# Three sets of PE transposes replaced by transposing transfers in a gated-slot-attention layer, with a later output projection and a residual that accumulates in a transfer

**Profiler page.** How to read it: one execution, slowest core, us unless ns; L and a number is a source line. 1 busy time by engine, 2 the same in 40 slices (tenths; PEclk the granted TensorE clock), 3 DMA queues, 4 the chain that set the end, 5 groups by cost and what they waited for, 6 DMA issues and landing times.

```text
span 1075.0 us, 21512 instructions; the slowest of 8 cores (1073.0 to 1075.0 us)
## 1 busy us (share of the span) xinstructions
PE 966.3 (90%) x7648; PEld 652.3 (61%) x7648; DVE 600.9 (56%) x1293; ACT 484.5 (45%) x945; POOL 208.9 (19%) x172
## 2 busy tenths in 40 slices
PE   0663699999999999999999999999999999999984
PEld 0533366767576666767576666767576676757552
DVE  2311474757466574757566475847557465847453
ACT  1222254455545454554545454554545444554522
POOL 2011102122131303122131302122131202113030
PEclk9978799999999999999999999999999999999996
DMA  9999304040221304030121304031120304011020
GB/s 150 180 164 205 48 1 129 2 124 6 59 71 39 91 1 128 2 110 20 50 80 31 99 1 129 1 90 40 41 89 13 116 2 128 2 50 41 1 89 40
DMA packets 33895, 71.51 MB, mean 67 GB/s; under 512 B 10992, under 2 KB 12272, under 8 KB 33792
## 3 DMA queue, kind: packets, MB, share of 16 engines
q1 hardware_dynamic: 25472, 54.94, 17.1%
q0 software_dynamic: 8320, 15.20, 9.5%
HBM read 68.53 MB, written 16.81 MB: 79 GB/s over the span
## 4 chain that ended last, share of the span: by engine, by line
PE 76%; issue 7%; DVE 7%; DMA 6%; ACT 3%; POOL 1%; DVEq 0%; SPq 0%; ACTq 0%; POOLq 0%
PE pD L327 38%; PE pD L315 27%; DMA wkt_sb<-wkt 3%; DVE o_bf L728 2%; DVE Pt L636 2%; ACT L999 2%; PE pT L518 2%; DMA lamrow<-lam 2%; PE pO L500 1%; PE pO L503 1%; PE pT L531 1%; PE pT L412 1%; DVE tmp L795 1%; DMA lbc<-lamrow 1%; PE pL L440 1%
## 5 line engine op out<-in xcount | busy, mean ns | idle before, releaser
L327 PE MATMUL pD<-wv_sb,xnT 128*128 128x512 bf16 x512 | 124.5, 388 | 5.7 <-DMA wv_sb<-wv 5.7
L267 POOL TENSOR_SCALAR xn_bf<-xb,negm,lnr 128x1024 bf16<-128x1024 f32 x32 | 53.6, 1681 | 382.1 <-ACT lnr L908 382.0
L315 PE MATMUL pD<-xnT,wk_sb 128*128 128x256 bf16 x1024 | 119.6, 274 | 4.7 <-DMA wk_sb<-wk 4.7
L315 PE MATMUL pD<-xnT,wq_sb 128*128 128x256 bf16 x1024 | 121.9, 274 | 1.7 <-DMA wq_sb<-wq 1.7
L315 PE MATMUL pD<-xk,wkt_sb 128*128 128x256 bf16 x1024 | 119.8, 273 | 3.7 <-DMA wkt_sb<-wkt 3.7
L327 PE MATMUL pD<-wrt_sb,xr 128*128 128x512 bf16 x512 | 115.0, 383 | 7.6 <-DMA wrt_sb<-wrt 7.6
L327 PE MATMUL pD<-wo_sb,oT 128*128 128x512 bf16 x512 | 117.5, 383 | 2.8 <-ACT oT L1006 2.8
L275 POOL TENSOR_TENSOR kact<-krelu 128x512 bf16<-128x512 bf16 x64 | 66.8, 1044 | 271.5 <-ACT krelu L947 271.5
L327 PE MATMUL pD<-wvt_sb,kact 128*128 128x512 bf16 x512 | 118.8, 380 | 0.0
L315 PEld LDWEIGHTS pD<-xnT,wk_sb 128*128 128x128 bf16 x1024 | 100.4, 98 | 19.1 <-issue 4.9
L315 PEld LDWEIGHTS pD<-xnT,wq_sb 128*128 128x128 bf16 x1024 | 99.3, 98 | 18.8 <-issue 1.9
(11 more groups left out here) (105 smaller groups left out, 1395.8 us busy)
## 6 DMA issues: line engine op xcount, KB each, us to landing
xb<-x SPq DMA_DIRECT2D x32, 512.0 KB, 4.1
F<-x SPq DMA_DIRECT2D x32, 512.0 KB, 5.1
out<-F SPq DMA_DIRECT2D x32, 512.0 KB, 5.3
lbc<-lamrow SPq DMA_DIRECT2D x16, 256.0 KB, 4.8
wq_sb<-wq POOLq DMA_DIRECT2D x1, 2048.0 KB, 24.9
wk_sb<-wk POOLq DMA_DIRECT2D x1, 2048.0 KB, 25.1
wrt_sb<-wrt POOLq DMA_DIRECT2D x1, 2048.0 KB, 40.5
wv_sb<-wv POOLq DMA_DIRECT2D x1, 2048.0 KB, 33.0
```

Source lines behind the costliest of these rows:

```text
L267: e.tensor_scalar(out=xn_bf[:, j * 1024:(j + 1) * 1024], in0=xb[j][:], scalar1=negm[:, j:j + 1], scalar2=lnr[:, j:j + 1], op0=ALU.add, op1 ...
L315: m = e.matmul(out=bank[:, t2 * 256:(t2 + 1) * 256], lhsT=wt[:, d * 1024 + (2 * g + t2) * 128:d * 1024 + (2 * g + t2) * 128 + 128], rhs=sr ...
L327: m = e.matmul(out=bank[:], lhsT=src(d), rhs=wt[:, d * 1024 + h2 * 512:d * 1024 + h2 * 512 + 512], start=(d == 0), stop=(d == 7))
```

**Starting point.**

| what | value |
|---|---|
| time, median of 3 runs | 1078.52 us (1078.43 to 1079.47) |
| the profiled execution: its time, its span | 1076.58 us, 1075.0 us |
| PE busy | 966.3 us (90%) |
| VectorE, ScalarE, GpSimd busy | 600.9, 484.5, 208.9 us |
| PE, the 256 transposes each of tokens, keys, read-out | 20.8, 19.5, 19.9 us busy |
| GpSimd, the add into F (feed-forward plus x), 64 of them | 81.1 us, mean 1267 ns |
| a plain 512 KB load of x, issue to landing, median | 4.1 us (xb), 5.1 us (F) |
| a 512 KB store of the output, issue to landing, median | 5.3 us |
| granted TensorE clock, mean of a core | 0.971 to 0.973 |

**Task.**

```
xn = layernorm(x)
# attention: 4 heads, 256 features a head, 64 slots a head
q, k = silu(xn @ Wq), silu(xn @ Wk);  v = xn @ Wv
f = log_sigmoid(xn @ Wf) / 8;         s = 1 - exp(f)
# a recurrence over tokens, for each head:
hk = hk * exp(f) + k (outer) s;       p = softmax(q/16 @ hk)
hv = hv * exp(f) + s (outer) v;       o = p @ hv
attn = (o * rsqrt(mean(o*o) + eps) * g_norm_w) @ Wo
# feed-forward with a shift by one token
xr, xk = mu * xn + (1 - mu) * xn_prev        # mu_r, mu_k
ffn = sigmoid(xr @ W_r) * (relu(xk @ W_k)**2 @ W_v)
out = x + attn + ffn
```

**Modification.**

- Tokens, keys and read-out are turned by transposing transfers, issued by the sync engine from SBUF to SBUF; the 48 transposes of a stage on PE, the six PSUM copies on ScalarE and their waits go. `Sp` and `Pt` are still turned on PE.
- The transposed tokens have two buffers (alternating by stage), the transposed read-out has two (by chunk), and the transposed keys of both chunks come from one transfer.
- The output projection comes later in a stage: after the first and second kf groups instead of beside the v groups.
- `gated_ffn` writes its product straight into F. x is added to it by a transfer with an accumulating write, issued by GpSimd (`add_x`); the load of F and the add on GpSimd go.
- In the first stage `wo` is loaded only after the last gates have landed, and the sync engine no longer waits for `wk` and `wkt`.
- On VectorE the decay of the key state is a step of its own, done later, and both read-outs are normalized one after the other.

```diff
 @@ dense_order
-        order += [("v", 4 * s), ("v", 4 * s + 1)]
+        order += [("v", 4 * s), ("v", 4 * s + 1), ("v", 4 * s + 2), ("kf", 4 * s)]
         order += [("wo", p), ("wo", p + 1)] if s else []
-        order += [("v", 4 * s + 2)]
+        order += [("kf", 4 * s + 1)]
         order += [("wo", p + 2), ("wo", p + 3)] if s else []
-        order += [("kf", 4 * s + g) for g in range(4)]
-        order += [("v", 4 * s + 3)]
+        order += [("kf", 4 * s + 2), ("kf", 4 * s + 3), ("v", 4 * s + 3)]
 @@ sync
+            def tokens_by_feature(c):
+                s, j = c // 2, c % 2
+                w.wait_ge(S["g_xn"], c + 1)
+                w.wait_ge(S["t_v"], 4 * (s - 1))
+                w.wait_ge(S["v_mixk"], 9 * (s - 1))
+                e.dma_start_transpose(out=xnT3[s % 2][:, :, 16 + j * 128:144 + j * 128],
+                                      in_=xn_bf[:, j * 1024:(j + 1) * 1024]).then_inc(S["d_xT%d" % j], 16)
+
+            def out_by_feature(c):
+                j = c % 2
+                w.wait_ge(S["v_osc"], 4 * c + 4)
+                w.wait_ge(S["t_wo"], 2 * (c - 1))
+                e.dma_start_transpose(out=oT[j][:].rearrange("p (i t) -> p i t", i=8), in_=o_bf[j][:]
+                                      ).then_inc(S["d_oT%d" % j], 16)
...
-            w.wait_ge(S["d_wk"], 16)
+            tokens_by_feature(0)
+            tokens_by_feature(1)
             load_x(1)
-            w.wait_ge(S["d_wkt"], 16)
-            load_F(0)
-            load_F(1)
+            def keys_by_token(s):
+                w.wait_ge(S["s_k"], 4 * s + 4)
+                w.wait_ge(S["t_hk"], 2 * s)
+                e.dma_start_transpose(out=kT[:].rearrange("p (n f) -> p n f", n=16), in_=k_sb[:]
+                                      ).then_inc(S["d_kT"], 16)
+
             for s in range(NS):
+                keys_by_token(s)
+                if s > 0:
+                    out_by_feature(2 * s - 2)
+                    out_by_feature(2 * s - 1)
+                if s + 1 < NS:
+                    tokens_by_feature(2 * s + 2)
+                    tokens_by_feature(2 * s + 3)
                 if s + 2 < NS:
                     load_x(s + 2)
                 last_gates(s)
                 if s > 0:
                     store(2 * s - 2)
                     store(2 * s - 1)
-                    load_F(2 * s)
-                    load_F(2 * s + 1)
 @@ gpsimd
-            def add_ffn(s, g):
...
-                e.tensor_tensor(out=f, in0=f, in1=tmp[n % 2][:], op=ALU.add).then_inc(S["g_F"], 1)
+            def add_x(c):
+                j = c % 2
+                w.wait_ge(S["v_vf"], 2 * c + 2)
+                e.dma_start(out=F_sb[j][:], in_=x_d[c * 128:(c + 1) * 128, :], accum_op=ALU.add
+                            ).then_inc(S["d_F%d" % j], 16)
...
-            for nm in ("wk", "wrt", "wf", "wv", "wkt", "wvt", "wo"):
+            for nm in ("wk", "wrt", "wf", "wv", "wkt", "wvt"):
                 load_w(nm)
             for s in range(NS):
                 if s + 1 < NS:
                     normalize(s + 1)
+                if s == 0:
+                    w.wait_ge(S["d_letc"], 16)
+                    load_w("wo")
                 for g in range(4):
                     square(s, g)
-                for g in range(4):
-                    add_ffn(s, g)
+                add_x(2 * s)
+                add_x(2 * s + 1)
 @@ tensor, the loop over stages
                 v(s, 0)
-                if old:
-                    out_by_feature(c0 - 2)
                 v(s, 1)
-                keys_by_token(c0)
-                if old:
-                    wo(c0 - 2, 0)
-                    wo(c0 - 2, 1)
-                    out_by_feature(c0 - 1)
                 decays(s)
                 v(s, 2)
                 scores(c1)
+                kf(s, 0)
+                if old:
+                    wo(c0 - 2, 0)
+                    wo(c0 - 2, 1)
+                slots_by_slot(s)
+                kf(s, 1)
                 if old:
                     wo(c0 - 1, 0)
                     wo(c0 - 1, 1)
-                keys_by_token(c1)
-                kf(s, 0)
-                slots_by_slot(s)
-                kf(s, 1)
...
-                if s + 1 < NS:
-                    tokens_by_feature(c0 + 2)
                 vf(s, 0)
                 token_weights(c0)
-                if s + 1 < NS:
-                    tokens_by_feature(c1 + 2)
 @@ vector
-                e.scalar_tensor_tensor(out=tmp[n % 2][:], in0=t_r[:, g * 512:(g + 1) * 512], scalar=1.0,
+                e.scalar_tensor_tensor(out=F_sb[g // 2][:, g % 2 * 512:g % 2 * 512 + 512], in0=t_r[:, g * 512:(g + 1) * 512], scalar=1.0,
                                        in1=bank_of("vf", n)[:], op0=ALU.add, op1=ALU.mult
...
-                w.wait_ge(S["g_F"], 2 * c + h2 + 1)
+                w.wait_ge(S["d_F%d" % j], 16 * (c // 2 + 1))
...
                     normalize_out(c0 - 2)
+                    normalize_out(c0 - 1)
                 mask_a(c0)
-                if old:
-                    normalize_out(c0 - 1)
                 split_log(s)
+                mask_a(c1)
+                slots(s)
                 if old:
                     add_attention(c0 - 2, 0)
                     add_attention(c0 - 2, 1)
-                mask_a(c1)
-                slots(s)
+                slots_by_slot(s)
                 if old:
                     add_attention(c0 - 1, 0)
                     add_attention(c0 - 1, 1)
-                slots_by_slot(s)
                 logits(c0)
                 key_state(c0)
...
                 mask_b(c0)
+                key_decay(c0)
                 gated_ffn(s, 1)
```

More of the change, by code:

```diff
@@ L21 @@
     "d_const", "d_x0", "d_x1", "d_F0", "d_F1", "d_out0", "d_out1",
-    "d_row", "d_lbc", "d_letc",
+    "d_row", "d_lbc", "d_letc", "d_kT", "d_xT0", "d_xT1", "d_oT0", "d_oT1",
     "d_wq", "d_wk", "d_wrt", "d_wf", "d_wv", "d_wkt", "d_wvt", "d_wo",
@@ L48 @@
     "s_seq", "s_rstd", "s_q", "s_k", "s_r", "s_v", "s_kf", "s_ocp", "s_ssq", "s_rms",
-    "s_e", "s_l", "s_lam", "s_gate", "s_kT", "s_oT", "s_sme", "s_xT",
-    "g_xn", "g_kact", "g_F",
+    "s_e", "s_l", "s_lam", "s_gate", "s_sme",
+    "g_xn", "g_kact",
     "t_q", "t_k", "t_r", "t_v", "t_kf", "t_vf", "t_wo", "t_f", "t_d",
-    "t_A", "t_kT", "t_ST", "t_lg", "t_hk", "t_hv", "t_PtT", "t_B", "t_o", "t_oT", "t_xT",
+    "t_A", "t_ST", "t_lg", "t_hk", "t_hv", "t_PtT", "t_B", "t_o",
 )
@@ L126, in build_program @@
         c_one = sb("c_one", [128, 1], F32)
-        xnT = sb("xnT", [128, 8 * 258], BF16)
-        xnT3 = xnT[:].rearrange("p (i t) -> p i t", i=8)
+        xnT = [sb("xnT0", [128, 8 * 272], BF16), sb("xnT1", [128, 8 * 272], BF16)]
+        xnT3 = [t[:].rearrange("p (i t) -> p i t", i=8) for t in xnT]
         xr = sb("xr", [128, 2048], BF16)
@@ L142, in build_program @@
         krelu = [sb("krelu0", [128, 512], BF16), sb("krelu1", [128, 512], BF16)]
-        tmp = [sb("tmp0", [128, 512], F32), sb("tmp1", [128, 512], F32)]
         t_e = sb("t_e", [128, 512], F32)
@@ L154, in build_program @@
         ST = sb("ST", [128, 512], BF16)
-        kT = [sb("kT0", [128, 1024], BF16), sb("kT1", [128, 1024], BF16)]
+        kT = sb("kT", [128, 2048], BF16)
         Am = [sb("Am0", [128, 512], BF16), sb("Am1", [128, 512], BF16)]
@@ L166, in build_program @@
         o_bf = [sb("o_bf0", [128, 1024], BF16), sb("o_bf1", [128, 1024], BF16)]
-        oT = sb("oT", [128, 1024], BF16)
-        sqs = sb("sqs", [128, 1024], BF16)
+        oT = [sb("oT0", [128, 1024], BF16), sb("oT1", [128, 1024], BF16)]
         bst = sb("bst", [128, 24], F32)
@@ L206, in load_x @@
                     e.dma_start(out=xb[j][:], in_=x_d[c * 128:(c + 1) * 128, :]).then_inc(S["d_x%d" % j], 16)
[L208 to L211, removed]
             def last_gates(s):
@@ L245, in _ @@
                     store(2 * s - 1)
-                    load_F(2 * s)
-                    load_F(2 * s + 1)
+            out_by_feature(2 * NS - 2)
+            out_by_feature(2 * NS - 1)
             store(2 * NS - 2)
@@ L263, in normalize @@
                 w.wait_ge(S["s_rstd"], s + 1)
-                w.wait_ge(S["t_xT"], 2 * s)
                 for j in (0, 1):
+                    w.wait_ge(S["d_xT%d" % j], 16 * s)
                     w.wait_ge(S["d_x%d" % j], 16 * (s + 1))
@@ L333, in q @@
                 w.wait_ge(S["d_wq"], 16)
-                w.wait_ge(S["s_xT"], 2 * s + 2)
-                by_feature("q", s, g, w_sb["wq"], lambda d: xnT3[:, d, 2:258])
+                w.wait_ge(S["d_xT0"], 16 * (s + 1))
+                w.wait_ge(S["d_xT1"], 16 * (s + 1))
+                by_feature("q", s, g, w_sb["wq"], lambda d: xnT3[s % 2][:, d, 16:272])
             def k(s, g):
                 w.wait_ge(S["d_wk"], 16)
-                by_feature("k", s, g, w_sb["wk"], lambda d: xnT3[:, d, 2:258])
+                by_feature("k", s, g, w_sb["wk"], lambda d: xnT3[s % 2][:, d, 16:272])
             def r(s, g):
@@ L351, in v @@
```

(87 more changed lines are left out.)

**Outcome.** The edit cost 1.2% of the run time.

| | before | changed |
|---|---|---|
| median time | 1078.77 us | 1093.23 us |
| ratio to before, 95% interval | | 1.0116 (1.0068 to 1.0164) |
| span of the profiled execution | 1075.0 us | 1092.3 us |
| PE busy | 966.3 us (90%) | 942.5 us (86%) |
| VectorE, ScalarE, GpSimd busy | 600.9, 484.5, 208.9 us | 577.2, 392.0, 150.0 us |

A forecast was written before the change was run, and what follows sets the result against it. PE was taken to bound the kernel from the end of the weight loads to the tail; 1078.5 - 57 (stages) - 10 (start) + 8 (tail) + 8 (stalls) gave about 1027 us, range 1000 to 1080.

The forecast's parts named there:

- the later projection: In each stage, projection three dense groups and the decays later: the 0.95 us wait for the normalized read-out should go.
- whatever leaves PE's order there shortens the time: From the end of the weight loads to the tail: PE bounds the kernel, waiting only 13.2 + 6.8 us.
- what the transposes cost on PE: In each stage, six blocks of eight transposes leave PE at 0.44 us each: 2.65 us less.
- stalls for the transfers: In each stage, latency of the transposing transfers: 0.5 us of stall added, 8 us in all.
- The way to a slower time that I had named: Transposes in one queue take 10 us or more per 256 KB, filling a stage: near 1120 us; slower given 0.21.
- the start: While weights load: wo and F leave that traffic, sync engine no longer waits for wkt; 10 us less.
- the tail: At the kernel's end: last two read-outs go through transfers with no other work to cover them; about 8 us back.

**Why the prediction of 1027 us was wrong.**

**The main cause.** The change moved the output projection from ahead of the decay matmuls to behind them. The decay matmuls sum the log gates over the tokens of a chunk and read them as two bf16 parts, `l_hi` and `l_lo`; VectorE makes these parts (the split) after it has normalized the read-out. Before, the projection's two groups (3.46 us of PE work), three blocks of transposes (1.32 us) and a wait of 0.95 us lay between the first v group and the decays, beside the second v group; the split was done 1.84 us before PE asked for it. With the projection and the transposes gone from there, PE comes to the decays some 3.5 us before the split is done. It stands 3.67 us in one stage, 51.3 us in 14 stages, and its clock then falls, so that the next v group and scores take 1.7 us longer in that stage. On average the low clock cost about 2.1 us a stage: from the decays at 159.95 us to those at 971.09 us, 13 stages took 62.40 us each, and without the stand of 3.67 us and what is behind it a stage takes 56.65 us.

Three runs show it. With the decays alone moved three steps later in the changed kernel, the time fell from 1093.2 to 1005.7 us. With the projection alone moved in the kernel before, which has no transposing transfer, PE stood 2.0 us at the decays and the time rose from 1078.8 to 1128.2 us. With the projection alone put back in the changed kernel, the decays waited no more (1073.3 us), though PE then stood about 2.8 us a stage at the projection itself, for the transposed read-out, and VectorE finished the split during that stand. Another way to the same end was not run: in the stage with the 3.67 us ScalarE has the log gates ready 2.8 us before VectorE begins to split them (528.96 and 531.78 us), since the normalization comes first in VectorE's order; with the two exchanged the split could by estimate be done up to 2.8 us sooner, at the price of a later read-out.

**The step that failed.** I took the later projection as a change that only removes a wait: it "comes three dense groups and the decays later", and I counted the time that this gives the read-out, 0.95 us a stage. I did not count what it takes from the step that now comes earlier, and so put the new wait at the decays at nothing; it measured 3.67 us a stage, with about 2.1 us of low clock behind it. Everything behind a removed piece of PE work is reached sooner, and each of its inputs needs its own margin. The margin of the decays, 1.84 us, could be read in the trace of the kernel before by setting the end of VectorE's `l_lo` (528.20 us) beside the start of PE's decays (530.04 us); the list of PE's waits could not show it, since a wait that is just covered is not in it. That "whatever leaves PE's order there shortens the time" holds only as far as such margins reach.

**Right: what the transposes cost on PE.** I put 0.44 us on each of six blocks of transposes and 0.95 us on the wait for the read-out, 3.6 us a stage. With the decays alone moved three steps later a stage takes 56.65 us instead of 60.80, 4.15 us less; the wait of 0.44 us for the softmax weights went too, which I had not counted. In the changed kernel the sum closes: -2.65 (transposes) - 0.95 and - 0.44 (the two waits) + 3.67 (the stand) + 1.56 (v group) + 0.12 (scores) = 1.31 us, against 62.12 - 60.80 = 1.32 measured.

**Too cautious: stalls for the transfers.** I added 8 us for stalls, and as the worst case took 10 us for a transfer of 256 KB. The transposing transfers landed in about 3 to 4 us (queue, kind, count, median us from issue to landing):

```profile
xnT<-xn_bf SPq DMA_TRANSPOSE x32, 3.0
...
oT<-o_bf SPq DMA_TRANSPOSE x32, 3.3
kT<-k_sb SPq DMA_TRANSPOSE x16, 3.7
```

After the start and before the tail PE never waits for one of them in the changed kernel. The way to a slower time that I had named, transfers that fill the stage and end near 1120 us, is not the one that happened: that the kernel became slower does not bear out the 0.21 given to it.

**Mis-sized: the start and the tail.** I took 10 us off the start. The first q matmul of the second stage begins at 127.78 us instead of 130.21, only 2.4 us sooner. PE's longest wait up to 128 us, and the sync engine's issues (start us, us):

```profile
PE pD L334 <- DMA xnT<-xn_bf: 50.5, 1, 50.5
...
```

```profile
13.17 18.95 SPq L227 DMA_TRANSPOSE xnT<-xn_bf  x2
...
66.85 14.46 SPq L247 DMA_TRANSPOSE kT<-k_sb  x1
81.41 19.65 SPq L227 DMA_TRANSPOSE xnT<-xn_bf  x2
...
102.25 0.30 SPq L207 DMA_DIRECT2D lamrow<-lam  x1
```

While the weights load, the first transposing transfers land up to 35.5 us after their issue: the tokens arrive at 50.5 us, where PE had begun q at 26.7 us. And the issue of one or two such transfers holds the sync engine for 14 to 20 us, so that the last gates of the first stage are sent at 102.25 us, later than in the kernel before (87.97 us).

For the tail I added 8 us, since the last two read-outs go through transfers with no work to cover them. From the end of the last feed-forward group to the end of the kernel it takes 1092.3 - 1061.95 = 30.4 us instead of 1075.0 - 1042.49 = 32.5. The transfers cost nothing against the transposes and copies: from the first matmul of the last read-out to the end it is 24.7 us in both. The 2.1 us were gained ahead of that matmul, on two waits of PE for VectorE (2.19 + 3.38 us before, 1.40 + 2.05 us after); the longer of them, before and then after:

```profile
1050.31 0.37 PE L500 MATMUL pO<-v_sb,Bm 128*128 128x256 bf16 x1 [3.38 <-DVE Bm L652]
```

```profile
1067.64 0.37 PE L504 MATMUL pO<-v_sb,Bm 128*128 128x256 bf16 x1 [2.05 <-DVE Bm L617]
```

Start and tail together gained 4.6 us; the stages between them lost 21.9. Neither is the cause of the outcome.

Without the step that failed the sum would have been off the other way. With the decays alone moved, the time of 1005.7 us is 21 us below the forecast: there the stages gave back 62.9 us, where I had 57 less 8 of stalls, the start 7.4 where I had 10, and the tail 2.3 where I had added 8.

**What to carry to other kernels.**

When work is moved away from in front of an instruction, that instruction is reached sooner: for each of its inputs, set the time at which it is ready beside the time at which the engine will now ask for it, and move the instruction along if the margin is smaller than the work taken out. Here one line moved by three steps was worth 8% (1093.2 to 1005.7 us), and the split was then done only 0.16 us before PE asked for it. A list of waits shows only the margins that are used up already.

**What the runs showed of the hardware that was not expected.**

- **Behind a stand of 2 to 4 us the clock mostly fell, and PE lost 1.3 to 2.5 us in the next groups.** Behind stands of 3.67, 2.70 and 2.04 us on an engine that had been busy, the granted clock of the next stretch was 0.57, 0.67 and 0.57 (in the changed kernel, with the projection put back, and with the projection alone moved in the kernel before). Taken over all stages, the next groups were slowed behind all 15 stands of the first (2.53 to 3.75 us), behind 14 of 15 of the second (2.58 to 3.97 us) and behind 10 of 12 stands of 2.04 us of the third; they were not behind its two of 1.18 us, nor behind the stand of 0.95 us in the kernel before, where the clock stayed at 1.00:

```profile
520.00:532.00 12.00, 11.05 (x78) 5.95 (x77) 7.88 (x14) 8.07 (x15) 3.49 (x2) 1.00 0.29 87
```

  The page "TensorE: Matmul & The Clock Gate" of the Trainium skill says (Part 1: The HAM clock gate) that the clock gate has only a full and a half level, and that an idle engine gets the half one. The traces agree on the levels, with matmuls that take 1.9 times as long (3.28 us for eight against 1.73); in the rows the low clock shows behind the stand, while the stand of 3.67 us itself has 1.00.
- **The subtraction of the split takes twice as long in the stages where GpSimd works beside it.** In the first and the last stage GpSimd is idle during it and it takes 0.69 us; in the 14 stages between it runs beside GpSimd's normalization and takes 1.49 us (the tile's instructions with durations in ns, min/median/max; then VectorE, GpSimd and, in the last stage, PE at the decays):

```profile
L732 DVE TENSOR_TENSOR l_lo<-t_l,l_hi x16: 691/1494/1495, 78.2 to 1031.2; 128x512 bf16<-128x512 f32 x16
```

```profile
78.16 0.69 DVE L732 TENSOR_TENSOR l_lo<-t_l,l_hi 128x512 bf16<-128x512 f32 x1
...
1031.24 0.69 DVE L732 TENSOR_TENSOR l_lo<-t_l,l_hi 128x512 bf16<-128x512 f32 x1
```

```profile
79.03 2.36 POOL L285 TENSOR_SCALAR xn_bf<-xb,negm,lnr 128x1024 bf16<-128x1024 f32 x2 [18.05 <-ACT lnr L878]
...
530.47 3.11 POOL L285 TENSOR_SCALAR xn_bf<-xb,negm,lnr 128x1024 bf16<-128x1024 f32 x2 [25.95 <-ACT lnr L878]
```

```profile
1032.08 0.38 PE L406 MATMUL pL<-l_hi,utri_sb 128*128 128x512 bf16 x1 [2.53 <-DVE l_lo L732]
```

  In the last stage the cast to `l_hi` is shorter too (0.42 us against 0.74), and PE's stand is 2.53 us instead of 3.67: the whole 1.1 us of the difference is in these two instructions. The kernel before has the same overlap (1.42 us), so it is no part of what the change did. The page "SBUF — State Buffer" of the Trainium skill (Who interferes with whom) says that a VectorE instruction with two inputs in SBUF contends with a GpSimd instruction that reads SBUF; the rows of the subtraction agree with it.
- **Issuing a transposing transfer takes the sync engine long when the DMA engines are full:** 14.46 us for one of the keys while the weights load and the 16 DMA engines are 90% busy or more, against a median of 1.4 us over all stages.
